# A fourth buffer for the full probabilities in a vision-transformer layer (wavelet tokenizer, causal attention, expert layer)

## Chip, cores and metric

One core of one Trainium2 chip runs the whole program. The metric is the device time of one execution in microseconds (us), as the median of several executions; lower is better. The engines are named as in the profile: PE is the matrix engine, ACT ScalarE, DVE VectorE, POOL GpSimd, SP the engine that issues most of the transfers.

## The reference, cut to what matters

Sixteen images of 256 x 256 numbers pass three stages: a wavelet split and merge with gates ("tok"), causal attention over 256 rows with 16 heads of 16 numbers each, and a layer of 16 experts that each take the best 32 rows of an image. The change lies in the attention:

```python
scores = (jnp.einsum('bqhd,bkhd->bhqk', q, k) + mask) * inv_scale
attn = jax.nn.softmax(scores, axis=-1)
out = jnp.einsum('bhqk,bkhd->bqhd', attn, v)
return out.reshape(b, s, h * hd)
```

```python
h = _L0_tok_ref(x, ...)
h = h + _L0_attn_ref(_layernorm(h, axis=-1), ...)
h = h + _L0_ffn_ref(_layernorm(h, axis=-1), ...)
```

## The kernel before

The program has two parts that run one after the other. `front` holds the wavelet stage, the attention and the router; `experts` holds the expert layer. Each engine has its own program, written out by hand, and semaphores tie the programs together.

The attention is a software pipeline over "ticks". An image takes 12 ticks, and each engine walks through the same ticks; in a tick it does what is due for several images at once, each a fixed number of ticks behind the first. `scores` (PE, offset 0) makes the scores of a pair of heads and `max_scores` (DVE) their row maxima; `exp_scores` (PE, offset `EX` = 22) makes the transposed scores again, with the negated maxima as two more rows of the contraction, in one of two PSUM banks `scoresT_ps`. These maxima go by way of memory: DVE writes `negmax_lo`, SP issues the transfer at L510, and `exp_scores` of an image begins only when it has landed. That transfer stands in SP's queue behind twelve loads of the head stacks of a later image, which start when DVE's `k_lo` of that image (L949) has been written out.

A tile of full probabilities, 128 x 512 numbers in 32-bit floats, takes these steps, twelve tiles an image and 192 in all:

1. ACT, tick t: `exps` takes the exponential of the PSUM bank into a buffer `probs_full` (`pf`).
2. ACT, tick t+1, right behind the exponential of the NEXT tile: `probs_hi` rounds the buffer to 16-bit floats (the high half).
3. POOL, tick t+1: `probs_lo` subtracts the high half from the full values (the low half), which frees the buffer.
4. PE, four to five ticks behind `exp_scores`: `times_v` multiplies both halves by the values.

There are three buffers, used in turn: the exponential of tile N waits until POOL has made the low half of tile N-3. Two semaphores count the low halves, `pb_done` for the first two tiles of a group of three and `pc_done` for the third. In the order of ACT's program:

```python
b, r = due(t, EX)
if b >= 0:
    exps(b, r)
b, r = due(t, EX + 1)
if b >= 0:
    probs_hi(b, r)
```

The other work of the same ticks that the prediction speaks of: on ACT `k_hi` (L814) and the copy of the router's hidden rows out of the bank `mix_a_ps` (L905), for which PE's projection of the values (L562 into `mix_a_ps`) waits; on DVE `k_lo` (L949), row maxima (L939, L943) and the layer norm's rows `hn` (L999); on POOL two small steps of the layer norm (L337, L339), a sum into `hacc` (L411) and two operations on the values (L404, L407).

Of the kernel before, what the change touches and what calls it, by code (L numbers as in the profile page):

```python
# [7 lines left out]
ACT = mybir.ActivationFunctionType  # L8
# [8 lines left out]
P = 128  # L17
# [22 lines left out]
def build_program(nc, x, Wa, ba, Wd1, bd1, Wd2, bd2, Wd3, bd3, Wq, bq, Wk, bk, Wv, bv, rw1, rw2, w1, w2, w3, out):  # L40
# [18 lines left out]
    with ExitStack() as ctx:  # L59
        sb = lambda n, s, d=F32: ctx.enter_context(nc.sbuf_tensor(n, s, d))  # L60
        ident = sb("ident", [P, P])
        rh = sb("router_hidden", [P, B * S])
        with ExitStack() as early:
            sbe = lambda n, s, d=F32: early.enter_context(nc.sbuf_tensor(n, s, d))
            xr0 = sbe("x_rows0", [P, 4, D])
            W0 = [[sbe(f"w{m + 1}_{x}0", [P, 1024], F32R) for x in ("hi", "lo")] for m in range(3)]
            sel = selection_tiles(sbe, S, E, CAP)
            sel.xr0, sel.W0, sel.raw = xr0, W0, [sbe(f"w_raw{m}", [P, 1024]) for m in range(3)]

        with ExitStack() as mid:  # L70
            sbm = lambda n, s, d=F32: mid.enter_context(nc.sbuf_tensor(n, s, d))
            qf = [sbm("q_hi", [P, 2, S], F32R), sbm("q_lo", [P, 2, S], F32R)]
            WT = {}
            for m in "qkv":
                WT[m] = [sbm(f"W{m}T_hi", [P, KT, D], F32R), sbm(f"W{m}T_lo", [P, KT, D], F32R)]
            kf = [sbm("k_hi", [P, 2, S], F32R), sbm("k_lo", [P, 2, S], F32R)]
            xT = [sbm("xT_hi", [P, 2, S], F32R), sbm("xT_lo", [P, 2, S], F32R)]
            hn1 = sbm("hn1", [P, 2, D])
            vf = sbm("v_rest", [P, 2, D])
            QS0, KS0 = sbm("q_stack0", [P, J, 2, S], F32R), sbm("k_stack0", [P, J, S], F32R)  # L80
            V10 = sbm("v_ones0", [P, 2, H, 3 * HD + 1], BF16)
            hacc = sbm("hacc", [P, NT, D])
            identb = sbm("identb", [P, P], BF16)
            maskS = sbm("maskS", [P, 1, P], BF16)
            maskT = sbm("maskT", [P, 1, P], BF16)
            front(nc, x, Wa, ba, [Wd1, Wd2, Wd3], [bd1, bd2, bd3], Wq, Wk, Wv, bq, bk, bv, rw1, WT, hacc, rh, q_dram, k_dram, hn_dram,
                  out, ident, identb, h_dram, maskS, maskT, (qf, kf, xT, hn1, vf, QS0, KS0, V10), rw2, (w1, w2, w3), sel, (B, S, D, H, HD, E, CAP))
        experts(nc, rh, sel, w1, w2, w3, hn_dram, out, ident, (B, S, D, E, F, CAP))
# [80 lines left out]
def front(nc, x, Wa, ba, Wd, bd, Wq, Wk, Wv, bq, bk, bv, rw1, WT, hacc, rh, q_dram, k_dram, hn_dram, out, ident, identb, h_dram, maskS,  # L169
          maskT, shared, rw2, wexp, sel, dims):  # L170

    B, S, D, H, HD, E, CAP = dims
    J = H // 2
    NT = B * S // P
    NB = 12
# [9 lines left out]
    with ExitStack() as ctx:  # L185
        sb = lambda n, s, d=F32: ctx.enter_context(nc.sbuf_tensor(n, s, d))
# [3 lines left out]
        shift = sb("log_2048", [P, 1])  # L190
# [11 lines left out]
        with ExitStack() as first:  # L202
# [11 lines left out]
            bias = tb("bias", [P, 10])  # L214
# [25 lines left out]
        hn2T = sb("hn2T", [P, 2, S])  # L240
        PT0 = [[sb(f"probs_k0_{x}_{i}", [P, 4, S], F16) for x in range(2)] for i in range(3)]
        PT1 = [[sb(f"probs_k1_{x}_{i}", [P, 4, P], F16) for x in range(2)] for i in range(3)]
        pf = [sb(f"probs_full{i}", [P, 512]) for i in range(3)]
        SR = [ps(f"scores_ps{i}", [P, 512]) for i in range(2)]
        TR = [ps(f"scoresT_ps{i}", [P, 512]) for i in range(2)]
        OP = ps("out_ps", [P, 512])
# [38 lines left out]
        A, V, G = nc.scalar, nc.vector, nc.gpsimd  # L285
# [10 lines left out]
        def probs(b, x, n):  # L296

            g, y = n // 3, n % 3
            r = (NG * b + g) % 3
            return PT1[r][x][:] if y == 2 else PT0[r][x][:, 2 * y:2 * y + 2, :]  # L300
# [24 lines left out]
        def _(g):  # L325
# [15 lines left out]
            def probs_lo(b, n):  # L341
                N = NB * b + n
                g.wait_ge(pa_done, N + 1)
                G.tensor_tensor(probs(b, 1, n), pf[N % 3][:].rearrange("p (a q) -> p a q", a=4 if n % 3 == 2 else 2),  # L344
                                probs(b, 0, n), ALU.subtract).then_inc(pc_done if n % 3 == 2 else pb_done, 1)

            def tile(t):
# [7 lines left out]
            def ticks(t0, t1):  # L355
                for t in range(t0, t1):
# [42 lines left out]
                    if b >= 0:  # L399
                        probs_lo(b, r)  # L400
# [387 lines left out]
        def _(act):  # L788

            def exps(b, n):  # L790
                N = NB * b + n
                act.wait_ge(st_ps, N + 1)
                if N >= 3:
                    B0, n0 = divmod(N - 3, NB)
                    if n % 3 == 2:
                        act.wait_ge(pc_done, NG * B0 + n0 // 3 + 1)
                    else:
                        act.wait_ge(pb_done, 8 * B0 + 2 * (n0 // 3) + n0 % 3 + 1)
                A.activation(pf[N % 3][:], TR[n % 2][:], ACT.Exp, bias=shift[:], scale=float(HD) ** -0.5).then_inc(exp_done, 1)  # L799

            def probs_hi(b, n):
                N = NB * b + n
                act.wait_ge(exp_done, N + 1)
                if n % 3 == 0 and N // 3 >= 3:
                    act.wait_ge(o_ps, N // 3 - 2)
                A.activation(probs(b, 0, n), pf[N % 3][:].rearrange("p (a q) -> p a q", a=4 if n % 3 == 2 else 2),  # L806
                             ACT.Copy).then_inc(pa_done, 1)

            def parts_hi(b, m, bank, full, dst, sent, done):
# [23 lines left out]
            def ticks(t0, t1):  # L833
                for t in range(t0, t1):
# [29 lines left out]
# [5 lines that stand above are left out]
# [658 lines left out]
```

## Time and profile before

| | us |
|---|---|
| median of 3 runs | 1122.88 (1122.46 to 1124.04) |
| the profiled execution's own time | 1127.43 |
| its span, first to last instruction | 1125.6 |
| PE busy in the span | 987.4 (88%) |
| POOL busy | 733.0 (65%) |
| DVE busy | 681.8 (61%) |
| ACT busy | 590.8 (52%) |

A busy share is a mean over stages with different limits. The probabilities are made from 185.6 us (the first exponential) to 526.8 us (the end of the last low half); the expert part begins with PE's first transposes at 542.60 us. Times in the text are us from the start of the span.

### The profile page before, as it was taken

The page shows a single profiled execution, that of the slowest core. Times are in us where ns is not written, and L with a number is a line of the kernel's source. Part 1 is how long each engine was busy: PE and PEld are TensorE (multiplying, and loading weights), DVE is VectorE, ACT ScalarE, POOL GpSimd, SP SyncE. Part 2 cuts the span into 40 slices and gives each one's busy share as a digit, 9 for nine tenths or more (in the row PEclk, how much of TensorE's full clock was granted, in tenths as well). Part 3 has the DMA queues.
Part 4 walks back from the last instruction along what each step waited for, and adds up shares of the span by engine and source line. Part 5 has one row for each costly group of instructions (what it writes and reads, how often), then busy time and mean ns, then how long its engine had stood idle before and what let it go on. Part 6 is the DMA issues. An engine that isn't in the chain of part 4 may idle for free.

```text
span 1125.6 us, 19279 instructions
## 1 busy us (share of the span) xinstructions
PE 987.4 (88%) x7000; PEld 821.7 (73%) x7000; DVE 681.8 (61%) x1505; ACT 590.8 (52%) x1108; POOL 733.0 (65%) x667
## 2 busy tenths in 40 slices
PE   0536986999999989887799999999999999999996
PEld 0213465778778777664688888888888888888885
DVE  5868655899999877666654453454534445344441
ACT  0112223888888887788354444454444544445442
POOL 4454234898998878798377566575665756657554
PEclk9968898999999999897899999999999999999999
DMA  8223688879979967621344655554455544555333
GB/s 223 75 75 110 134 197 135 131 154 148 156 149 149 147 127 146 93 88 38 104 108 72 146 93 104 117 103 109 90 107 118 102 109 89 109 117 99 75 52 38
DMA packets 105951, 127.62 MB, mean 113 GB/s; under 512 B 12288, under 2 KB 92160, under 8 KB 104832
## 3 DMA queue, kind: packets, MB, share of 16 engines
q1 hardware_dynamic: 81280, 92.81, 38.3%
q0 software_dynamic: 24576, 33.57, 18.3%
q8 instruction: 56, 0.92, 0.4%
q14 instruction: 39, 0.32, 0.1%
HBM read 79.67 MB, written 46.14 MB: 112 GB/s over the span
## 4 chain that ended last, share of the span: by engine, by line
PE 47%; POOL 1%; DVE 1%; issue 1%; ACT 0%; DMA 0%; POOLq 0%; DVEq 0%; ACTq 0%
PE y_ps L1378 15%; PE gate_ps L1356 15%; PE value_ps L1356 15%; PE xT_ps L1339 2%; POOL out L1311 1%; POOL x_rows L1301 0%; DVE hidden_lo L1460 0%; DMA x_rows<-normed_scratch,slot_row 0%; DVE xg_lo L1456 0%; DVE top_index L129 0%; DVE top_index_f L1491 0%; DVE hidden L1470 0%; ACT L1421 0%; DVE top L125 0%; DVE work L131 0%
## 5 line engine op out<-in xcount | busy, mean ns | idle before, releaser
L1311 POOL DMA_INDIRECT out<-y_rows,slot_row x128 | 204.9, 1601 | 175.4 <-ACT y_rows L1414 145.0
L1470 DVE TENSOR_TENSOR hidden<-silu_g,value_ps 128x512 f32<-128x512 f32 x128 | 88.0, 688 | 296.2 <-PE value_ps L1356 162.8
L344 POOL TENSOR_TENSOR probs_k<-probs_full,probs_k 128x512 f16<-128x512 f32 x192 | 222.1, 1166 | 51.5 <-ACT probs_k L806 49.2
L1421 ACT ACTIVATE silu_g<-gate_ps 128x512 f32<-128x512 f32 x128 | 76.5, 598 | 273.6 <-PE gate_ps L1356 273.6
L799 ACT ACTIVATE probs_full<-scoresT_ps,log 128x512 f32<-128x512 f32 x192 | 131.0, 683 | 70.7 <-PE scoresT_ps L603 45.5
L1301 POOL DMA_INDIRECT x_rows<-normed_scratch,slot_row x124 | 136.8, 1103 | 42.4 <-issue 37.2
L1378 PE MATMUL y_ps<-w_hi,hidden_hi 128*128 128x256 f32 x512 | 144.9, 283 | 1.2 <-DVE hidden_lo L1460 1.1
L1378 PE MATMUL y_ps<-w_hi,hidden_lo 128*128 128x256 f32 x512 | 144.6, 282 | 0.0
L1378 PE MATMUL y_ps<-w_lo,hidden_hi 128*128 128x256 f32 x512 | 144.5, 282 | 0.0
L806 ACT ACTIVATE probs_k<-probs_full 128x512 f16<-128x512 f32 x192 | 119.5, 623 | 0.0
L1356 PE MATMUL gate_ps<-xg_hi,w_hi 128*128 128x512 f32 x256 | 103.7, 405 | 1.2 <-DVE xg_lo L1456 1.2
L943 DVE TENSOR_REDUCE row_max<-scores_ps 128x2 f32<-128x512 f32 x128 | 85.1, 669 | 28.9 <-PE scores_ps L587 28.9
L1356 PE MATMUL gate_ps<-xg_lo,w_hi 128*128 128x512 f32 x256 | 101.0, 394 | 0.0
L1356 PE MATMUL gate_ps<-xg_hi,w_lo 128*128 128x512 f32 x256 | 100.9, 394 | 0.0
L1356 PE MATMUL value_ps<-xg_hi,w_lo 128*128 128x512 f32 x256 | 100.7, 393 | 0.0
L1356 PE MATMUL value_ps<-xg_hi,w_hi 128*128 128x512 f32 x256 | 100.6, 393 | 0.0
L1356 PE MATMUL value_ps<-xg_lo,w_hi 128*128 128x512 f32 x256 | 100.5, 393 | 0.0
L1378 PEld LDWEIGHTS y_ps<-w_hi,hidden_hi 128*128 128x128 f32 x512 | 97.3, 190 | 2.9 <-DVE hidden_lo L1460 1.6
L1378 PEld LDWEIGHTS y_ps<-w_lo,hidden_hi 128*128 128x128 f32 x512 | 97.3, 190 | 1.3
L1378 PEld LDWEIGHTS y_ps<-w_hi,hidden_lo 128*128 128x128 f32 x512 | 97.3, 190 | 0.0
L1406 ACT ACTIVATE hidden_hi<-hidden 128x512 fp32r<-128x512 f32 x128 | 80.2, 626 | 18.0 <-DVE hidden L1470 18.0
L1460 DVE TENSOR_TENSOR hidden_lo<-hidden,hidden_hi 128x512 fp32r<-128x512 f32 x128 | 89.1, 696 | 0.1
(232 smaller groups left out, 2373.3 us busy)
## 6 DMA issues: line engine op xcount, KB each, us to landing
w_raw<-in_L_ffn_w SPq DMA_DIRECT2D x48, 512.0 KB, 4.1
q_stack<-q_scratch SPq DMA_DIRECT2D x96, 128.0 KB, 4.9
k_stack<-k_scratch SPq DMA_DIRECT2D x96, 128.0 KB, 7.9
x_tile<-in_x SPq DMA_DIRECT2D x4, 1024.0 KB, 5.1
h_scratch<-rec_tile SPq DMA_DIRECT2D x4, 1024.0 KB, 3.9
hacc<-h_scratch SPq DMA_DIRECT2D x4, 1024.0 KB, 5.5
q_scratch<-q_hi SPq DMA_DIRECT2D x16, 256.0 KB, 2.2
q_scratch<-q_lo SPq DMA_DIRECT2D x16, 256.0 KB, 2.5
```

The source lines that it names most:

```text
L344: G.tensor_tensor(probs(b, 1, n), pf[N % 3][:].rearrange("p (a q) -> p a q", a=4 if n % 3 == 2 else 2), probs(b, 0, n), ALU.subtract).then ...
L799: A.activation(pf[N % 3][:], TR[n % 2][:], ACT.Exp, bias=shift[:], scale=float(HD) ** -0.5).then_inc(exp_done, 1)
L806: A.activation(probs(b, 0, n), pf[N % 3][:].rearrange("p (a q) -> p a q", a=4 if n % 3 == 2 else 2), ACT.Copy).then_inc(pa_done, 1)
L943: V.tensor_reduce(m[:, 1, 2 * j:2 * j + 2], SR[n % 2][:].rearrange("p (a k) -> p a k", a=2), AX.X, ALU.max).then_inc(s_max, 1)
L1301: G.indirect_dma_start(out=xr[U % 2][:, j, :], out_offset=None, in_=hn_dram, in_offset=bass.IndirectOffsetOnAxis(ap=sel.idx[:, c, j, e:e + ...
L1311: G.indirect_dma_start(out=rows, out_offset=bass.IndirectOffsetOnAxis(ap=sel.idx[:, c, j, e:e + 1], axis=0), in_=ys[U % 2][:, j, :], in_of ...
L1356: ins = pe.matmul(bank[ft % 2][:], w[m][wi][:, kt * F + ft * P:kt * F + (ft + 1) * P], xg[U % 2][xi][:, kt, :], start=(n == 0), stop=(n == 5))
L1378: ins = pe.matmul(YP[st // 2][:, st % 2, :], hp[hi_][:, ft, st * P:(st + 1) * P], w[2][wi][:, ft * D:(ft + 1) * D], start=(ft == 0 and st ...
L1406: A.activation(hp[0][:, ft, :], hf[ft % 2][:], ACT.Copy).then_inc(hh_done, 1)
L1421: A.activation(sg[ft % 2][:], GP[ft % 2][:], ACT.Silu).then_inc(silu_done, 1)
L1460: V.tensor_tensor(hp[1][:, ft, :], hf[ft % 2][:], hp[0][:, ft, :].bitcast(F32), ALU.subtract).then_inc(hl_done, 1)
L1470: V.tensor_tensor(hf[ft % 2][:], sg[ft % 2][:], VP[ft % 2][:], ALU.mult).then_inc(hf_done, 1)
```

## The change

The list of buffers for the full probabilities gets a fourth member, and the three functions that use it count modulo 4 in place of 3. The exponential of tile N then waits for the low half of tile N-4, and which of the two counting semaphores it waits for follows from the position of tile N-4 in its group. No instruction is added, removed or moved on any engine. The new buffer takes 2 KB in each partition.

```diff
-        pf = [sb(f"probs_full{i}", [P, 512]) for i in range(3)]
+        pf = [sb(f"probs_full{i}", [P, 512]) for i in range(4)]
...
-                G.tensor_tensor(probs(b, 1, n), pf[N % 3][:].rearrange("p (a q) -> p a q", a=4 if n % 3 == 2 else 2),
+                G.tensor_tensor(probs(b, 1, n), pf[N % 4][:].rearrange("p (a q) -> p a q", a=4 if n % 3 == 2 else 2),
                                 probs(b, 0, n), ALU.subtract).then_inc(pc_done if n % 3 == 2 else pb_done, 1)
...
             def exps(b, n):
                 N = NB * b + n
                 act.wait_ge(st_ps, N + 1)
-                if N >= 3:
-                    B0, n0 = divmod(N - 3, NB)
-                    if n % 3 == 2:
+                if N >= 4:
+                    B0, n0 = divmod(N - 4, NB)
+                    if n0 % 3 == 2:
                         act.wait_ge(pc_done, NG * B0 + n0 // 3 + 1)
                     else:
                         act.wait_ge(pb_done, 8 * B0 + 2 * (n0 // 3) + n0 % 3 + 1)
-                A.activation(pf[N % 3][:], TR[n % 2][:], ACT.Exp, bias=shift[:], scale=float(HD) ** -0.5).then_inc(exp_done, 1)
+                A.activation(pf[N % 4][:], TR[n % 2][:], ACT.Exp, bias=shift[:], scale=float(HD) ** -0.5).then_inc(exp_done, 1)
...
-                A.activation(probs(b, 0, n), pf[N % 3][:].rearrange("p (a q) -> p a q", a=4 if n % 3 == 2 else 2),
+                A.activation(probs(b, 0, n), pf[N % 4][:].rearrange("p (a q) -> p a q", a=4 if n % 3 == 2 else 2),
                              ACT.Copy).then_inc(pa_done, 1)
```

This is ACT's program around `k_hi` and the copy at L905 in the middle of the attention, before the change. The first row is the exponential of an image's first tile; `pb_done` is the count that POOL's low halves of the first two tiles of a group raise, `pc_done` that of the third:

```order
L799 ACTIVATE probs_full0<-scoresT_ps0,log_2048 128x512 [waits a_pb_done,a_st_ps]
L806 ACTIVATE probs_k1_0_1<-probs_full2 128x512 [waits a_exp_done]
L814 ACTIVATE k_hi<-mix_b_ps,bqk 128x256 [waits a_k_written,a_k_ps]
L814 ACTIVATE k_hi<-mix_b_ps,bqk 128x256
L799 ACTIVATE probs_full1<-scoresT_ps1,log_2048 128x512 [waits a_pb_done,a_st_ps]
L806 ACTIVATE probs_k0_0_2<-probs_full0 128x512 [waits a_o_ps,a_exp_done]
L905 ACTIVATE router_hidden<-mix_a_ps 128x256 [waits a_rh_ps]
L799 ACTIVATE probs_full2<-scoresT_ps0,log_2048 128x512 [waits a_pc_done,a_st_ps]
```

The same place of ACT's program with the change:

```order
L799 ACTIVATE probs_full0<-scoresT_ps0,log_2048 128x512 [waits a_pc_done,a_st_ps]
L806 ACTIVATE probs_k1_0_1<-probs_full3 128x512 [waits a_exp_done]
L814 ACTIVATE k_hi<-mix_b_ps,bqk 128x256 [waits a_k_written,a_k_ps]
L814 ACTIVATE k_hi<-mix_b_ps,bqk 128x256
L799 ACTIVATE probs_full1<-scoresT_ps1,log_2048 128x512 [waits a_pb_done,a_st_ps]
L806 ACTIVATE probs_k0_0_2<-probs_full0 128x512 [waits a_o_ps,a_exp_done]
L905 ACTIVATE router_hidden<-mix_a_ps 128x256 [waits a_rh_ps]
L799 ACTIVATE probs_full2<-scoresT_ps0,log_2048 128x512 [waits a_pb_done,a_st_ps]
```

No row has moved; the buffer of a row and the count for which an exponential waits are all that differ.

## Rows read from the trace of the kernel before

**Rows 1.** The page, costliest groups: busy, mean ns | idle before, its releaser

```profile
L344 POOL TENSOR_TENSOR probs_k<-probs_full,probs_k 128x512 f16<-128x512 f32 x192 | 222.1, 1166 | 51.5 <-ACT probs_k L806 49.2
L799 ACT ACTIVATE probs_full<-scoresT_ps,log 128x512 f32<-128x512 f32 x192 | 131.0, 683 | 70.7 <-PE scoresT_ps L603 45.5
```

**Rows 2.** Sums by window: busy us of each engine, PEclk, DMA share, GB/s

```profile
300.00:325.00 25.00, 23.37 (x263) 19.80 (x263) 23.01 (x61) 21.43 (x42) 22.14 (x23) 1.00 0.91 148
420.00:424.00 4.00, 4.00 (x36) 3.26 (x36) 2.17 (x6) 2.08 (x5) 3.38 (x5) 0.52 0.39 131
500.00:526.00 26.00, 18.67 (x191) 11.97 (x190) 16.96 (x71) 22.62 (x40) 24.09 (x25) 0.87 0.10 32
```

**Rows 3.** Waits from 185 to 530 us: us in total, times, longest

```profile
ACT probs_full L799 <- POOL probs_k L344: 23.0, 37, 1.2
...
PE mix_a_ps L562 <- ACT router_hidden L905: 5.1, 10, 0.6
...
PE scoresT_ps L608 <- ACT probs_full L799: 4.3, 4, 1.7
PE scoresT_ps L601 <- ACT probs_full L799: 3.9, 7, 2.6
```

**Rows 4.** Timeline of ACT, 353 to 357 us: start, length, [idle before <-releaser]

```profile
353.93 0.69 ACT L799 ACTIVATE probs_full<-scoresT_ps,log 128x512 f32<-128x512 f32 x1 [0.88 <-POOL probs_k L344]
...
355.75 0.69 ACT L799 ACTIVATE probs_full<-scoresT_ps,log 128x512 f32<-128x512 f32 x1
...
356.84 0.39 ACT L905 ACTIVATE router_hidden<-mix_a_ps 128x256 f32<-128x256 f32 x1
```

**Rows 5.** Timeline of PE at the same place, and one image later

```profile
352.78 0.48 PE L601 MATMUL scoresT_ps<-q_stack,k_stack 98*128 98x512 f32 x1
353.10 0.28 PE L603 MATMUL scoresT_ps<-maskT,identb 128*128 128x256 bf16 x1
...
355.18 0.28 PE L603 MATMUL scoresT_ps<-maskT,identb 128*128 128x256 bf16 x1
...
357.38 0.36 PE L562 MATMUL mix_a_ps<-WvT_hi,xT_hi 128*128 128x256 f32 x1 [0.61 <-ACT router_hidden L905]
...
379.44 0.36 PE L562 MATMUL mix_a_ps<-WvT_hi,xT_hi 128*128 128x256 f32 x1 [0.35 <-ACT router_hidden L905]
```

**Rows 6.** Timeline of DVE and PE in an early image

```profile
228.76 0.88 DVE L949 SCALAR_TENSOR_TENSOR k_lo<-mix_b_ps,bqk,k_hi 128x256 fp32r<-128x256 f32 x2 [0.56 <-ACT k_hi L814]
233.64 0.55 PE L578 MATMUL scores_ps<-k_stack,q_stack 96*128 96x128 f32 x3 [0.79 <-DVE row_max L939]
```

**Rows 7.** Timeline of POOL, 493 to 522 us

```profile
493.90 2.33 POOL L344 TENSOR_TENSOR probs_k<-probs_full,probs_k 128x512 f16<-128x512 f32 x2 [0.21 <-ACT probs_k L806]
...
511.18 2.27 POOL L344 TENSOR_TENSOR probs_k<-probs_full,probs_k 128x512 f16<-128x512 f32 x2 [0.26 <-ACT probs_k L806]
513.72 2.28 POOL L344 TENSOR_TENSOR probs_k<-probs_full,probs_k 128x512 f16<-128x512 f32 x2 [0.26 <-ACT probs_k L806]
...
521.14 1.16 POOL L344 TENSOR_TENSOR probs_k<-probs_full,probs_k 128x512 f16<-128x512 f32 x1 [0.26 <-ACT probs_k L806]
```

**Rows 8.** Timeline of ACT, 512 to 514 us

```profile
512.43 0.69 ACT L799 ACTIVATE probs_full<-scoresT_ps,log 128x512 f32<-128x512 f32 x1 [0.21 <-POOL probs_k L344]
513.02 0.62 ACT L806 ACTIVATE probs_k<-probs_full 128x512 f16<-128x512 f32 x1
```

**Rows 9.** The negated maxima: median us to landing, SP's issue, PE's wait in another image

```profile
q_stack<-negmax_lo SPq DMA_DIRECT2D x15, 16.0 KB, 9.0
...
343.26 0.59 SPq L510 DMA_DIRECT2D q_stack<-negmax_lo  x1
...
375.08 0.50 PE L601 MATMUL scoresT_ps<-q_stack,k_stack 98*128 98x512 f32 x1 [0.78 <-DMA q_stack<-negmax_lo]
```

**Rows 10.** Timeline of DVE: the layer norm's rows at two places

```profile
348.55 2.08 DVE L999 TENSOR_SCALAR hn<-hacc,mean_var,rstd 128x256 f32<-128x256 f32 x2
...
413.15 0.73 DVE L999 TENSOR_SCALAR hn<-hacc,mean_var,rstd 128x256 f32<-128x256 f32 x2
```

## The prediction, made before the changed kernel was run

> **What bounds the kernel now.** I read the page first. It shows that the low half on POOL costs 1166 ns and the exponential on ACT 683 ns, 192 of each, and that both engines wait for others in these groups [rows 1]. A wait on an engine matters only where it reaches the chain that ends last, so I then read the sums by window. In the middle of the attention no engine has room: PE is busy 23.4 of 25 us, DVE 23.0, POOL 22.1, ACT 21.4, and the transfer engines 0.91 of the time. From 500 to 526 us the picture is another: POOL is busy 24.1 of 26 us, PE only 18.7 [rows 2]. The expert part starts when the first part is done and is not touched; whatever the attention gains or loses passes to the end.
>
> Third, the list of waits. The wait that the change attacks is there: ACT waits for POOL before an exponential 37 times, 23.0 us in all. PE waits for an exponential only 11 times, 8.2 us, and the longest of these, 2.6 us, stands behind a block of other ACT work at 410 to 415 us. So most of the 23.0 us are not passed on directly. There is a second way, though: PE waits 5.1 us in ten pieces for the copy at L905, which stands on ACT behind the late exponentials [rows 3]. Fourth, the timelines of the engines, where I followed each late exponential to whoever was waiting.
>
> **The change, part by part.** It adds, removes and moves no instruction. All it does is that an exponential of tile N no longer waits for the low half of N-3 but for that of N-4, which POOL ends one tile, about 1.1 us, earlier (2.27 us for two of them [rows 7]). The longest wait of this kind is 1.2 us [rows 3], so nearly all 37 go. What each is worth:
>
> *The middle.* The exponential at 353.93 began 0.88 us after ACT was free. PE had its bank ready at 353.10 + 0.28 = 353.38, so with the wait gone it can begin at 353.41, 0.52 us earlier. Behind it, ACT's row of a copy, two `k_hi` and the next exponential at 355.75 has no gap [rows 4]. That next one cannot gain all of it: its bank is ready at 355.18 + 0.28 = 355.46 [rows 5], so it starts at 355.49, a gain of 0.26. The copy at L905 at 356.84 moves by the same 0.26, and PE's wait of 0.61 at 357.38 becomes 0.35. The trace checks this by itself: one image later the exponential was not held by POOL (PE came late there, by a transfer), and the same wait at 379.44 is 0.35 [rows 5]. The ten waits divide so: six of 0.59 to 0.63 (at 272, 294, 315, 336, 357 and 401 us) and four of 0.35 to 0.37 make the 5.1 us [rows 3]. The six should shorten by 0.25 each. For the one at 357 the next image starts when its maxima land, at 375.08 [rows 9], and only about 0.1 us is kept, because DVE's `k_lo`, from which that transfer's chain starts, moves by little more. Sum: 5 x 0.25 + 0.1 = 1.35 us.
>
> The other ACT waits for POOL in the same images, one in each, end before an exponential after which ACT again waits for PE; they are worth nothing.
>
> *The early images.* At 228.76 DVE had waited 0.56 us for `k_hi`, which stood behind an exponential that POOL held up, and DVE then ran without a gap to the row maximum for which PE waited 0.79 us at 233.64 [rows 6]. The exponential can come about as much earlier as the one at 353.93, 0.52 us, and so can all of this: 0.5 us.
>
> *The tail.* From 500 us on POOL has gaps of 1.9 us in 26 [rows 2]; its own work sets the pace. Its remaining waits close a loop of this kind: the low half that starts at 511.18 is done after 1.16 us, at 512.34; the exponential starts at 512.43; behind it comes the copy of the tile before, 513.02 + 0.62 = 513.64; and POOL goes on at 513.72 [rows 7, 8]. That is 1.38 us from one low half's end to the start of the next but one, while the one between fills 1.12. The rest, 0.26 us, is idle. With four buffers the same loop spans two low halves, 2.24 us, which is more than 1.38, so the idle time goes. There are nine such waits between 493.90 and 521.14 [rows 7], of 0.19 to 0.27 us, 2.18 us together. I take 2.1, since one of them stands behind a chain of ACT's own. ACT can supply the tiles: it is busy 22.6 us where POOL is busy 24.1 [rows 2]. The last low half leads to the last image's attention, layer norm, router and gathers without other work that could be late, so the shift arrives at the end.
>
> Sum: 0.5 + 1.35 + 2.1 = 3.95, say 4.0 us. From below, the gain could be nothing, if a shift in the middle is absorbed and the tail finds another limit; from above, all of the 5.1 us at L905, POOL's whole idle time of 1.9 us from 500 us on, the three tail waits before that (0.6) and 0.5 early make 8 us. I stay near the lower middle, because every term has a row that bounds it. Against the profiled execution's own time, 1127.43, this gives 1123.4. That execution is 4.55 us above the median of the runs; the same difference from the median gives 1122.88 - 4.0 = 1118.9 us.
>
> **A rule that speaks against it.** The `hn` pair on DVE took 0.73 us where POOL was idle and 2.08 us where POOL was busy [rows 10], so POOL's work can hold DVE up. At 348.55 the pair is on the way to PE and already at its long form, so the change has nothing to worsen there, and in the tail POOL is busy with or without the change. The Trainium skill says in "SBUF — State Buffer", section "Who interferes with whom", that the port pair that DVE and GpSimd share is locked for a whole instruction, and that whichever comes second waits; by that rule a POOL that starts earlier may block DVE more often. The two rows agree with it.
>
> **The rivals.**
>
> *Transfers hold the middle (chance 0.22).* The maxima of an image take 9.0 us to land: issued at 343.26, they are there at about 352.3, and PE uses them at 352.78 [rows 5, 9]. There is half a microsecond of room there, and none at 375.08, where PE waits 0.78 us. Their chain starts at `k_lo`, which gains at most 0.1 us an image. If the images are paced by it, the middle's 1.35 us and part of the early 0.5 are lost: gain 2.1 to 2.4 us, 1120.6. For it: the transfer share of 0.91. Against: an image would have to shorten by more than the room, and it shortens by 0.25.
>
> *The transfers come later than before (0.07, the side of slower).* Each image that falls into the late case waits as at 375.08: 0.78 us and the 0.25 gained, about 1.0 us. Four more such images eat the gain; from seven on the kernel is over 0.2% slower, at 1125.9. Nothing in the change adds a transfer, but it moves all of them against each other.
>
> *PE's clock (within the ranges of the others).* From about 417 to 424 us the granted clock is near half, 0.52 in the sum, with PE busy all 4.00 us [rows 2], after PE's idle 2.6 us. Such a stretch costs half its length, some 3 us. One more or one fewer, because PE's gaps fall differently, moves the result by 1.5 to 3 us either way.
>
> *It does nothing (0.11).* All the waits for POOL are slack, and the loop in the tail is replaced by one through PE, which waits for exponentials too [rows 3]: 1122.9. Against: in the tail PE is busy only 18.7 of 26 us.
>
> *It gives more (0.10).* With POOL never in the way, ACT runs ahead and other waits on it go too: 5.5 to 8 us, 1116.
>
> **The numbers.** The forecast, a gain of 2.5 to 5.5 us, has 0.50; its own range is 1117.4 to 1120.4. The range for 8 times in 10 reaches from a gain of 6.1 to one of 0.6 us: 1116.8 to 1122.3. About 0.2%, 2.2 us, is what a measurement of this kernel can tell from no change. Faster by more than that: 0.50 + 0.10 and 0.06 of the first rival, 0.66; within it: the rest of that rival, nothing, and a little of the last, 0.28; slower 0.06.
>
> **What would show it.** Right: the waits of ACT for POOL before exponentials fall from 23.0 us to under 6, mostly in the tail; the waits of PE for L905 are 0.35 each, 3.5 in all; an image takes 21.0 in place of 21.3 us in the steady part; POOL's nine waits after 493 us are gone, and the last low half ends near 522.8 in place of 526.8. Wrong: PE's waits for the maxima grow by what the L905 waits lose (the transfers), the half-clock stretches change in number, `hn` pairs grow, or POOL keeps gaps in the tail with PE as their releaser.

## The result, and the profile after

| | median, us | lowest to highest, runs |
|---|---|---|
| before | 1124.17 | 1120.31 to 1127.86, 22 |
| with the change | 1120.60 | 1117.59 to 1126.27, 22 |

The ratio is 0.997, with a 95% interval from 0.9959 to 0.998: 3.4 us faster, between 2.2 and 4.6. The profiled execution took 1123.56 us (span 1121.8) where that of before took 1127.43 (span 1125.6). All of that difference is there when the expert part begins: its first transposes start at 538.84 us and not at 542.60.

The page of the profile first, costliest groups, the lines that answer to [rows 1]:

```profile
L344 POOL TENSOR_TENSOR probs_k<-probs_full,probs_k 128x512 f16<-128x512 f32 x192 | 221.6, 1167 | 48.3 <-ACT probs_k L806 46.4
L799 ACT ACTIVATE probs_full<-scoresT_ps,log 128x512 f32<-128x512 f32 x192 | 131.0, 682 | 66.7 <-PE scoresT_ps L603 60.0
```

The work is the same to about a nanosecond a row; only idle time differs. ACT idles almost as long as before (66.7 against 70.7 us), but now nearly all of it ends with PE. The waits from 185 to 530 us (total, times, longest) say it directly, beside [rows 3]:

```profile
ACT probs_full L799 <- PE scoresT_ps L603: 60.0, 61, 9.8
...
PE scoresT_ps L601 <- DMA q_stack<-negmax_lo: 11.9, 6, 7.3
...
PE mix_a_ps L562 <- ACT router_hidden L905: 3.6, 10, 0.4
...
ACT probs_full L799 <- POOL probs_k L344: 3.2, 4, 1.6
...
PE scoresT_ps L601 <- ACT probs_full L799: 2.9, 2, 2.6
```

ACT's waits for POOL fell from 23.0 to 3.2 us and PE's waits for L905 from 5.1 to 3.6. The middle, on ACT at the place of [rows 4]:

```profile
352.83 0.69 ACT L799 ACTIVATE probs_full<-scoresT_ps,log 128x512 f32<-128x512 f32 x1 [0.96 <-PE scoresT_ps L603]
...
354.91 0.69 ACT L799 ACTIVATE probs_full<-scoresT_ps,log 128x512 f32<-128x512 f32 x1
...
356.01 0.38 ACT L905 ACTIVATE router_hidden<-mix_a_ps 128x256 f32<-128x256 f32 x1
```

And PE at the same place, with the next image's start and copy, beside [rows 5, 9]:

```profile
352.17 0.49 PE L601 MATMUL scoresT_ps<-q_stack,k_stack 98*128 98x512 f32 x1 [0.34 <-DMA q_stack<-negmax_lo]
...
356.53 0.35 PE L562 MATMUL mix_a_ps<-WvT_hi,xT_hi 128*128 128x256 f32 x1 [0.36 <-ACT router_hidden L905]
...
373.83 0.51 PE L601 MATMUL scoresT_ps<-q_stack,k_stack 98*128 98x512 f32 x1 [0.37 <-DMA q_stack<-negmax_lo]
...
378.21 0.36 PE L562 MATMUL mix_a_ps<-WvT_hi,xT_hi 128*128 128x256 f32 x1 [0.35 <-ACT router_hidden L905]
```

The 0.61 at L562 has become 0.36, as the prediction had it. What it had only as a rival is there too: at 352.17 PE waits 0.34 us for the maxima, where before they landed half a microsecond ahead of it. The same wait is new at 267 us (0.49).

The tail on POOL, beside [rows 7]:

```profile
489.90 1.20 POOL L344 TENSOR_TENSOR probs_k<-probs_full,probs_k 128x512 f16<-128x512 f32 x1 [0.95 <-ACT probs_k L806]
491.27 2.28 POOL L344 TENSOR_TENSOR probs_k<-probs_full,probs_k 128x512 f16<-128x512 f32 x2 [0.17 <-ACT probs_k L806]
493.74 1.16 POOL L344 TENSOR_TENSOR probs_k<-probs_full,probs_k 128x512 f16<-128x512 f32 x1 [0.19 <-ACT probs_k L806]
495.08 1.16 POOL L344 TENSOR_TENSOR probs_k<-probs_full,probs_k 128x512 f16<-128x512 f32 x1 [0.19 <-ACT probs_k L806]
496.58 1.16 POOL L344 TENSOR_TENSOR probs_k<-probs_full,probs_k 128x512 f16<-128x512 f32 x1 [0.34 <-ACT probs_k L806]
...
508.33 5.64 POOL L344 TENSOR_TENSOR probs_k<-probs_full,probs_k 128x512 f16<-128x512 f32 x5 [0.22 <-ACT probs_k L806]
515.16 3.39 POOL L344 TENSOR_TENSOR probs_k<-probs_full,probs_k 128x512 f16<-128x512 f32 x3
519.58 3.43 POOL L344 TENSOR_TENSOR probs_k<-probs_full,probs_k 128x512 f16<-128x512 f32 x3
```

From the last image's first tiles on, low halves now follow each other five in a row where there were two. In the image before it (493.74 to 496.58) the waits are still there. On ACT, at the same place:

```profile
492.45 0.69 ACT L799 ACTIVATE probs_full<-scoresT_ps,log 128x512 f32<-128x512 f32 x1 [0.16 <-PE scoresT_ps L603]
...
495.30 0.69 ACT L799 ACTIVATE probs_full<-scoresT_ps,log 128x512 f32<-128x512 f32 x1 [0.30 <-PE scoresT_ps L603]
```

The exponentials there wait for PE: with the one loop open, another of nearly the same length closes.

**One profile holds more than the change.** PE's first `exp_scores` started at 184.50 us before, at 184.29 with the change, and between 178.3 and 183.3 in the eleven kernels below whose starts are in the table; that part of the program has no probabilities in it, and tail only and middle only (182.88, 182.51) do exactly the same work up to there as before, so one span stands some 2 us from another for no reason of the change's. In the kernels with the K loads moved (experiments 6 to 9) this start is no neutral point: the maxima of the first image stand behind K loads too, and PE's wait for them there is 3.5 to 4.9 us, and 1.8 with all of the K loads moved, where the other kernels of the table show 5.1 to 7.3. The table leaves that part of their gain out. I read the attention from that start, in five stretches between PE's first `exp_scores` rows of images 0, 10, 13, 14 and 15 and the end of the last low half:

| kernel | image 0 at | 0 to 10 | 10 to 13 | 13 to 14 | 14 to 15 | 15 to end | sum |
|---|---|---|---|---|---|---|---|
| before | 184.50 | 211.6 | 70.5 | 21.0 | 16.9 | 22.25 | 342.3 |
| the change | 184.29 | 210.6 | 68.4 | 20.8 | 17.7 | 21.20 | 338.7 |
| tail only | 182.88 | 211.2 | 68.6 | 20.9 | 17.7 | 21.22 | 339.6 |
| middle only | 182.51 | 210.0 | 68.7 | 20.8 | 17.1 | 22.26 | 338.9 |
| split, 3 buffers | 181.50 | 211.4 | 67.0 | 20.7 | 17.7 | 22.26 | 339.1 |
| split, 4 buffers | 182.12 | 207.8 | 66.1 | 20.6 | 16.6 | 20.75 | 331.9 |
| new order, 3 buffers | 180.91 | 207.8 | 67.6 | 20.5 | 16.7 | 20.39 | 333.0 |
| new order, 4 buffers | 183.25 | 211.2 | 69.0 | 20.7 | 16.2 | 20.39 | 337.4 |
| new order, 2 buffers | 182.63 | 211.7 | 69.4 | 21.7 | 18.6 | 22.56 | 343.9 |
| new order, split, 3 buffers | 180.88 | 203.2 | 62.5 | 19.7 | 16.3 | 20.34 | 322.0 |
| new order, split, 4 buffers | 180.36 | 202.7 | 62.5 | 19.1 | 16.7 | 20.45 | 321.4 |
| new order, all K loads late, 3 | 178.31 | 205.1 | 61.7 | 20.3 | 17.0 | 20.31 | 324.3 |
| split, L905 first, 3 buffers | 180.37 | 206.6 | 64.8 | 21.1 | 18.1 | 22.24 | 332.8 |

The stretch from image 10 to 13 shows the trap: the change took 2.1 us less there, but so did "tail only", in which those images wait as before. Every kernel of the table took less there than the profile of before; it is what differs between executions, and not the change. One kernel has such a difference in its first stretch: "split, 3 buffers" alone runs at half clock for 3.4 us from 232 us on, so the split is compared from image 3 on below.

### The profile page after: what moved, and what is told of

Read it like the earlier page. It is cut to its first block, busy times and chain, and to the rows that moved or that the text cites. A ratio compares the mean times of both kernels' runs of the same rounds, so it can differ in the third digit from the quotient of the medians.

```text
span 1121.8 us, 19278 instructions
## 1 busy us (share of the span) xinstructions
PE 987.3 (88%) x7000; PEld 822.9 (73%) x7000; DVE 681.4 (61%) x1505; ACT 589.8 (53%) x1108; POOL 732.5 (65%) x667
## 4 chain that ended last, share of the span: by engine, by line
PE 48%; POOL 1%; DVE 1%; issue 1%; ACT 0%; DMA 0%; POOLq 0%; DVEq 0%
PE y_ps L1378 15%; PE gate_ps L1356 15%; PE value_ps L1356 15%; PE xT_ps L1339 2%; POOL out L1311 1%; POOL x_rows L1301 0%; DVE hidden_lo L1460 0%; DMA x_rows<-normed_scratch,slot_row 0%; DVE xg_lo L1456 0%; DVE top_index L129 0%; DVE top_index_f L1491 0%; DVE hidden L1470 0%; ACT L1421 0%; DVE top L125 0%; DVE work L131 0%
## 5 line engine op out<-in xcount | busy, mean ns | idle before, releaser
L1311 POOL DMA_INDIRECT out<-y_rows,slot_row x128 | 205.1, 1603 | 175.9 <-ACT y_rows L1414 146.0
L799 ACT ACTIVATE probs_full<-scoresT_ps,log 128x512 f32<-128x512 f32 x192 | 131.0, 682 | 66.7 <-PE scoresT_ps L603 60.0
L806 ACT ACTIVATE probs_k<-probs_full 128x512 f16<-128x512 f32 x192 | 119.7, 624 | 0.0
```

Source lines behind the costliest of these rows:

```text
L799: A.activation(pf[N % 4][:], TR[n % 2][:], ACT.Exp, bias=shift[:], scale=float(HD) ** -0.5).then_inc(exp_done, 1)
L806: A.activation(probs(b, 0, n), pf[N % 4][:].rearrange("p (a q) -> p a q", a=4 if n % 3 == 2 else 2), ACT.Copy).then_inc(pa_done, 1)
L1311: G.indirect_dma_start(out=rows, out_offset=bass.IndirectOffsetOnAxis(ap=sel.idx[:, c, j, e:e + 1], axis=0), in_=ys[U % 2][:, j, :], in_of ...
```

## The experiments

All ratios are to the kernel before, timed beside it on the same chip; microseconds are the ratio times 1123. Different experiments ran on different chips, so two of them are compared by their ratios, and the difference of two ratios is uncertain by some 3 us. "The copy" is ACT's high half (L806) unless L905 is named. Line numbers of kernels with the split are higher by 3.

**1 and 2. The fourth buffer in one part of the images alone.** Both have the four buffers; the wait is the old one (three tiles back) in the other part.

```diff
-                    B0, n0 = divmod(N - 4, NB)
+                    B0, n0 = divmod(N - (3 if N < 14 * NB else 4), NB)      # tail only
+                    B0, n0 = divmod(N - (4 if N < 14 * NB else 3), NB)      # middle only
```

> Four buffers, but an exponential of the first fourteen images still waits for the low half of three tiles before; only images 14 and 15 use the fourth buffer. Theory 1 (the prediction's two loops; the fourth buffer is worth about 1.9 us up to image 13 and about 2.1 us in the tail): 2.1 us less than the kernel before, ratio 0.998, and the waits of PE for the copy at L905 stay at about 5.1 us. Rival (the transfers of the maxima hold the middle, all of the gain is the tail's): the whole gain of 3.5 us, ratio 0.997. Rival (the tail is worth nothing, the gain is the middle's or chance of the clock): no difference, 1.000.

> The reverse: the fourth buffer is used up to image 13, and the exponentials of images 14 and 15 wait for the low half of three tiles before. Theory 1: 1.5 to 1.9 us less than the kernel before, ratio 0.9985; PE's waits for L905 at 0.35 each, 3.6 us in all; POOL's waits of 0.26 us from 500 us on are back. Rival (transfers hold the middle): 0 to 0.5 us, ratio 1.000. Rival (the tail is worth nothing): the whole 3.5 us, 0.997.

Measured: tail only 0.9987 (0.9972 to 1.0002), 1.5 us; middle only 0.9983 (0.997 to 0.9995), 1.9 us. Their sum is the change's 3.4, within intervals of some 1.5 us to either side each. The waits of tail only, 185 to 530 us:

```profile
ACT probs_full L799 <- POOL probs_k L344: 19.1, 29, 1.3
...
PE mix_a_ps L562 <- ACT router_hidden L905: 4.9, 10, 0.6
```

and of middle only:

```profile
ACT probs_full L799 <- POOL probs_k L344: 6.7, 11, 2.0
...
PE mix_a_ps L562 <- ACT router_hidden L905: 3.5, 10, 0.4
```

PE's waits for L905 follow the buffer in the middle, and nothing else. In the tail, POOL in middle only:

```profile
503.16 2.35 POOL L344 TENSOR_TENSOR probs_k<-probs_full,probs_k 128x512 f16<-128x512 f32 x2 [0.26 <-ACT probs_k L806]
505.76 2.28 POOL L344 TENSOR_TENSOR probs_k<-probs_full,probs_k 128x512 f16<-128x512 f32 x2 [0.26 <-ACT probs_k L806]
508.31 2.28 POOL L344 TENSOR_TENSOR probs_k<-probs_full,probs_k 128x512 f16<-128x512 f32 x2 [0.26 <-ACT probs_k L806]
```

The waits of 0.26 are back, and the last image takes 22.26 us against 21.22 in tail only, as before and after differ (22.25, 21.20). So the buffer is worth 1.05 us in the last image, in these two pairs. It gained nothing in the image before; both kernels with it took 0.6 to 0.8 us longer there. The rivals that put all of the gain in one part are unlikely by the times but not excluded: 0.997, itself uncertain by 0.001, lies just outside the interval of tail only and at the edge of that of middle only. What speaks against them is the waits: each half of the images loses its own.

**3. Two buffers.** `N % 2` in the three places and `divmod(N - 2, NB)`.

> Two buffers. Theory 1: the loop runs low half of N-2, exponential of N, copy of N-1, low half of N-1, and holds one low half only: 0.09 + 0.69 + 0.62 + 1.16 = about 2.56 us a tile, 31 us an image in place of 21.3; 150 us more than before, near 1275 us, with ACT waiting for POOL at nearly every exponential. Rival (the order of ACT's rows does not matter, only POOL's and PE's work does): under 20 us more.

Measured: 1275.8 us, one run. POOL in the steady part:

```profile
349.01 1.16 POOL L344 TENSOR_TENSOR probs_k<-probs_full,probs_k 128x512 f16<-128x512 f32 x1 [1.38 <-ACT probs_k L806]
351.55 1.15 POOL L344 TENSOR_TENSOR probs_k<-probs_full,probs_k 128x512 f16<-128x512 f32 x1 [1.38 <-ACT probs_k L806]
```

A low half starts every 2.54 us, where 2.56 was worked out from the same loop as the tail's, and the kernel takes 153 us more, as the theory had it; the rival had under 20. The 1.38 us that POOL idles is the loop's path through ACT: with three buffers one low half (1.12) lies beside it and 0.26 stays open, with two none does.

**4. Three buffers, and the copy (the high half) ahead of the next exponential.** The new order of two blocks in ACT's program, buffers as before:

```diff
+                    b, r = due(t, EX + 1)
+                    if b >= 0:
+                        probs_hi(b, r)
                     b, r = due(t, EX)
                     if b >= 0:
                         exps(b, r)
-                    b, r = due(t, EX + 1)
-                    if b >= 0:
-                        probs_hi(b, r)
```

> Three buffers, but in ACT's program the copy (high half) of a tile stands ahead of the next tile's exponential in place of behind it. Theory 1: the copy no longer stands behind a waiting exponential, so POOL gets the next tile 0.7 us earlier and the tail's loop opens without a fourth buffer: POOL's waits of 0.26 us after 500 us go, 2 us less. In the middle each exponential of which the bank is ready comes 0.6 us later, but the waits for POOL go as well: between 1 us less and 1 us more there; in all 1 to 3 us less than before. Rival (the buffer itself is needed): POOL's waits stay, no gain, or up to 5 us more where PE waits for exponentials that come later.

Measured: 0.9923 (0.9904 to 0.9943), 8.7 us less, where the theory had 1 to 3. The tail went as expected, 20.39 us for the last image. The surprise is the middle, where images 7 and 8 start 20.68 us apart:

```profile
325.91 0.50 PE L601 MATMUL scoresT_ps<-q_stack,k_stack 98*128 98x512 f32 x1 [0.48 <-DMA q_stack<-negmax_lo]
...
346.59 0.50 PE L601 MATMUL scoresT_ps<-q_stack,k_stack 98*128 98x512 f32 x1 [0.49 <-DMA q_stack<-negmax_lo]
```

The view of ACT shows why: the copy at L905 now stands right behind the exponential, with the high half behind it, so it comes about half a microsecond earlier.

```profile
307.98 0.69 ACT L799 ACTIVATE probs_full<-scoresT_ps,log 128x512 f32<-128x512 f32 x1
308.57 0.38 ACT L905 ACTIVATE router_hidden<-mix_a_ps 128x256 f32<-128x256 f32 x1
308.83 0.63 ACT L806 ACTIVATE probs_k<-probs_full 128x512 f16<-128x512 f32 x1
```

PE's waits for L905 in the middle are gone, and the waits for the maxima have taken their place, eleven of them:

```profile
PE scoresT_ps L601 <- DMA q_stack<-negmax_lo: 12.3, 11, 4.9
```

That gave two questions: is L905 all of it (9), and what is under the maxima (6 to 8)?

**5. The new order with four and with two buffers.**

> Four buffers and the copy of a tile ahead of the next tile's exponential. With three buffers this order left 2.1 us of ACT's waits for POOL and gave 8.4 us. Theory (the order of the two rows on ACT is what matters, the buffer only slackens a loop that the order had tightened): the same as with three buffers within 1.5 us, ratio 0.992. Rival (buffer and order add up): another 3 us less, 0.989.

> Two buffers and the copy ahead of the next exponential. Theory: the loop is exponential, copy, low half, 0.69 + 0.62 + 1.16 and about 0.15 of hand-over = 2.6 us, but it holds two tiles, 1.3 us each, 15.7 us an image, less than PE's 21; where other rows of ACT stand between, a tile is late. I expect between 1115 and 1135 us, 140 us or more below the two buffers in the old order (1275.8). Rival (two buffers are too few in any order): above 1200 us.

Measured: four buffers 0.9953 (0.9935 to 0.9971), so 3 us slower than three; two buffers 1.0017 (1.0002 to 1.0032), 1123.7 us, 152 below the two buffers in the old order. So two buffers in the new order are within 0.3% of three in the old. The loss with four was in neither theory; it is at the edge of what can be told, since the intervals of 0.9953 and 0.9923 overlap. Of PE's waits in the attention only one is clearly longer than with three:

```profile
PE scoresT_ps L601 <- DMA q_stack<-negmax_lo: 17.3, 11, 4.9
```

with a single wait of 3.04 us at 394.44, and the maxima's median time to landing 9.4 us against 8.7.

**6. Half of the K loads behind the maxima ("split"), old order, four and three buffers.** Three of the six loads of an image's K stack go two ticks later, behind the transfer of the maxima in SP's queue; nothing is added or removed. The function `stacked` takes the halves to load as one more argument, and the call at `KP + 7` stands right behind the maxima's transfer in SP's program (which carries them straight from the engines' buffer into the head stacks, not by way of memory):

```diff
-            def stacked(b, dram, stack, done, parts):
+            def stacked(b, dram, stack, done, parts, halves=(0, 1)):
...
-                for a in range(2):
+                for a in halves:
...
+                    b, r = due(t, KP + 7)
+                    if r == 0:
+                        stacked(b, k_dram, KS, k_written, (0, 0, 1), (1,))
...
                     b, r = due(t, KP + 5)
                     if r == 0:
-                        stacked(b, k_dram, KS, k_written, (0, 0, 1))
+                        stacked(b, k_dram, KS, k_written, (0, 0, 1), (0,))
```

> Four buffers as in the change, and three of the six loads of the K stacks of an image are issued behind the transfer of the maxima in place of ahead of it, so that the maxima land 3 to 5 us earlier and no longer at PE's heels. Theory (the transfers of the maxima took back part of the fourth buffer's gain in the middle): PE's waits for the maxima at 267, 352, 374 and 441 us in the changed kernel (0.3 to 0.5 us each) go, images of 21.0 us throughout, 1 to 2 us less than the changed kernel, ratio to the kernel before 0.996. Rival (those waits were slack that another wait replaces at once): as the changed kernel, 0.997. Rival (the K stacks become late for the scores): PE waits for the stacks, 2 us or more above.

> Three buffers in the old order of ACT's rows, and half of the K loads of an image behind the maxima: the partner of the same split with four buffers, which took 0.9904 of the kernel before. The difference of the two is what the fourth buffer is worth with the transfers out of its way. Theory (the transfers took back a part of the buffer's gain): images of 21.26 us in the middle with waits of 0.6 us for the copy at L905, against 21.0 with four buffers, ratio 0.995, so that the buffer is worth 4 to 5.5 us here in place of 3.4. Rival (the two add up): 0.9935, a difference of 3.4 us. Rival (the split takes away what the buffer was good for): under 2 us of difference, 0.991.

Measured: four buffers 0.9904 (0.9889 to 0.9919), 10.8 us; three 0.9937 (0.9916 to 0.9959), 7.1 us. The split is worth some 7 us with either, where the forecast for four buffers was 1 to 2. With four buffers the maxima land after 7.0 us and not 8.6: 1.6 us earlier and not 3 to 5, and yet at least 1.2 us before PE needs them in images 1 to 12. Image 8 with three buffers, then with four, from 7's start to its own:

```profile
329.04 0.48 PE L604 MATMUL scoresT_ps<-q_stack,k_stack 98*128 98x512 f32 x1
...
350.33 0.48 PE L604 MATMUL scoresT_ps<-q_stack,k_stack 98*128 98x512 f32 x1
```

```profile
326.87 0.48 PE L604 MATMUL scoresT_ps<-q_stack,k_stack 98*128 98x512 f32 x1
...
347.89 0.48 PE L604 MATMUL scoresT_ps<-q_stack,k_stack 98*128 98x512 f32 x1
```

21.29 and 21.02 us, and so in every image from 3 to 10 (21.28 to 21.33, and 21.00 to 21.04). This is the forecast's 21.3 and 21.0, undisturbed. From the start of image 3 to that of image 10 the buffer is worth 1.9 us in the split (149.0 to 147.1); without the split the same stretch went from 149.5 to 149.2 with the change and to 148.5 in middle only, 0.3 and 1.0 us. Tail only, which in these images does what the kernel before does, took 150.1, so the yardstick itself moves by 0.6 us, and the gains are 0.3 to 0.9 and 1.0 to 1.6. The profiles thus suggest that the transfers took back a part of the middle's gain, of a size that they don't settle. In the timed runs the two add up (3.7 us, with some 3 us of uncertainty on that difference, against 3.4); they don't tell the theories apart. The split's own 7 us lie elsewhere. One part is the wait of 3.0 us for the maxima at 463 us, of which 0.4 is left: with four buffers that image takes 19.2 us where it took 21.9. Another stands ahead of the table's first column, PE's wait for the first image's maxima, before and with three buffers and the split:

```profile
184.50 0.79 PE L601 MATMUL scoresT_ps<-q_stack,k_stack 98*128 98x512 f32 x1 [7.23 <-DMA q_stack<-negmax_lo]
```

```profile
181.50 0.80 PE L604 MATMUL scoresT_ps<-q_stack,k_stack 98*128 98x512 f32 x1 [4.81 <-DMA q_stack<-negmax_lo]
```

**The tail, a third pair.** The two kernels of the split tell more of the tail than experiments 1 and 2. The last image takes 22.26 us with three buffers and 20.75 with four, the one before it 17.7 and 16.6. POOL in the last image, with three buffers and then with four:

```profile
504.98 2.28 POOL L344 TENSOR_TENSOR probs_k<-probs_full,probs_k 128x512 f16<-128x512 f32 x2 [0.26 <-ACT probs_k L809]
```

```profile
494.75 10.20 POOL L344 TENSOR_TENSOR probs_k<-probs_full,probs_k 128x512 f16<-128x512 f32 x9
```

That is 1.5 and 1.1 us, 2.6 in the two images in which the prediction had 2.1, against 1.05 and a loss of 0.8 without the split. In these two profiles the half-clock stretch does not lengthen in the image before the last (mean granted clock 1.00 there with three buffers, 0.95 with four); in the last image it is 0.85 and 0.92, so a part of the 1.5 can be the clock's.

**7. New order and split together, three and four buffers.**

> Three buffers, the copy ahead of the next exponential, and half of the K loads behind the maxima. With the new order alone PE waited for the maxima eleven times, 12.3 us, and an image of the middle took 20.7 us. Theory (the transfers are what binds then): those waits fall under 6 us and the kernel takes 3 us less than with the new order alone, ratio 0.990. Rival (another limit stands right behind, PE at 24 of 25 us busy): less than 1 us, 0.992.

> Four buffers, the copy ahead of the next exponential, and the split of the K loads. With three buffers and the same two edits: 0.9837. In the new order a fourth buffer made the kernel 3 us slower, with PE's waits for the maxima at 17.3 us in place of 12.3. Theory (that loss was a matter of when transfers land): with the split it goes, and four buffers equal three within 1 us, 0.984. Rival (the fourth buffer itself costs, by POOL's earlier work against DVE's): 2 to 4 us slower than three, 0.987.

Measured: three 0.9837 (0.9822 to 0.9853), 1103.25 us, 9.7 us below the new order alone where the theory had 3; four 0.9804 (0.9775 to 0.9833), 1102.02 us, 22 us below the kernel before. With three buffers the waits for the maxima fell from 12.3 to 1.1 us. The fourth buffer no longer costs, which speaks for the transfers and against POOL's earlier work as the cause of the 3 us that it lost in the new order. DVE's rows say the same: `hn` took 930 ns with three buffers there and 920 with four. The fourth buffer brings at most a little either: with three buffers ACT waits 4.5 us for POOL, with four 0.3, and PE's waits for exponentials are almost the same (7.4 and 6.7 us).

**8. All six K loads behind the maxima, new order, three buffers.** The call at `KP + 5` moves to `KP + 7` whole.

> Three buffers, the copy ahead of the next exponential, and all six K loads of an image behind the maxima, not three. Theory: the maxima land still earlier, which is worth nothing more, while the K stacks land some 5 us later; they had about 4 us of room before the scores, so PE waits for them by up to 1 us an image: 1103 to 1115 us. Rival (the stacks have room enough): 1103 us as with three of six.

Measured: 0.9812 (0.9774 to 0.9851), 1102.3 us. The rival was right: the stacks have room enough in every image but one, and whether three or six loads stand behind the maxima hardly matters to the time, although the maxima land after 4.7 us and not 7.4. The one wait of PE for a K stack:

```profile
182.75 1.11 PE L578 MATMUL scores_ps<-k_stack,q_stack 96*128 96x128 f32 x4 [3.09 <-DMA k_stack<-k_scratch]
```

PE's first wait for the maxima, just ahead of it, is 1.8 us and not 4.2, so the one about cancels the other.

**9. Only L905 moved.** Split, three buffers, old order; the copy of the router's hidden rows stands ahead of the high half (L872 in this kernel).

```diff
+                    b, r = due(t, RT + 1)
+                    if r == 0:
+                        act.wait_ge(rh_ps, b + 1)
+                        A.activation(rh[:, b * S:(b + 1) * S], MA[:, 0, :], ACT.Copy).then_inc(rh_done, 1)
                     b, r = due(t, EX + 1)
                     if b >= 0:
                         probs_hi(b, r)
...
-                    b, r = due(t, RT + 1)
-                    if r == 0:
-                        act.wait_ge(rh_ps, b + 1)
-                        A.activation(rh[:, b * S:(b + 1) * S], MA[:, 0, :], ACT.Copy).then_inc(rh_done, 1)
```

> Three buffers, half of the K loads behind the maxima, the old order of exponential and copy, and one row of ACT moved: the copy of the router's hidden rows (L905 of the kernel before, once an image) stands between the exponential and the high half, not behind the high half. No wait for POOL is touched. Its partner with the row at the old place took 0.9937, with images of 21.28 us and ten waits of PE for that copy, 6.6 us. Theory (in the middle an exponential's delay reaches PE only through this one copy, which then paces the image): the copy is done 0.5 us earlier, the waits for it fall from 6.6 to under 1.5 us, an image takes 20.7 us, and the kernel takes 4 to 6 us less than its partner, ratio 0.989, although ACT's waits for POOL stay above 20 us. Rival (ACT's waits for POOL are what the middle pays for, whatever stands behind them): no difference to the partner, 0.994.

Measured: 0.9895 (0.9872 to 0.9918), 1111.0 us, against 0.9937 and 1117.1 without it. Its waits, 185 to 530 us:

```profile
ACT probs_full L802 <- POOL probs_k L344: 25.8, 39, 1.5
...
PE mix_a_ps L565 <- ACT router_hidden L872: 0.6, 1, 0.6
```

ACT waits for POOL as much as ever, PE's waits for the copy went from 6.6 to 0.6 us, an image takes 20.77 us and not 21.28, and 4.7 us are gone (3.6 of them between the starts of images 3 and 10 in the profiles, 145.4 against 149.0). The last image stays at 22.24: this copy is worth nothing in the tail. This separates what the fourth buffer does in its two places.

## Why the prediction was right, and where its sizes were off

**The forecast of 4.0 us against 3.4 measured** (2.2 to 4.6). The mechanism held: two ways from POOL's buffer to the end, one through L905 and one through POOL's own loop. The single terms were less good than the sum, and that the sum came so near is partly luck: between the two profiles the attention shortened by 3.6 us, of which 2.1 lie in images 10 to 13, where tail only gained as much without the buffer.

**The middle, 1.35 us, L905 from 0.61 to 0.35.** Right in every figure that it names: ten waits of 0.35 and 0.36, 3.6 in all (3.5 forecast). Experiment 9 shows that this copy, not ACT's 23 us of waiting as such, is what paces an image. Less sure was the step from there to the end: of the 1.35 us the profiles show 0.3 (the change) and 1.0 (middle only) between images 3 and 10, against a yardstick that moves by 0.6, and 1.9 where the transfers are out of the way.

**The early 0.5 us.** In the profile PE's wait for the row maximum is at 232.91, 0.50 us in place of the 0.79 of [rows 6], so 0.3 and not 0.5. From image 0 to 3 the change took 0.7 us less than before and middle only 0.6, but tail only, in which the buffer does nothing there, took 1.0 less: single profiles can't settle this term, and it was not timed alone.

**The tail, 2.1 us.** By the profiles this is the term that was mis-sized for the change as it stands: 1.05 us in the last image, found alike in two pairs of kernels, and nothing in the one before. The times can't tell: tail only gained 1.5 us, anywhere from nothing to 3.1. The loop was read rightly, 1.38 against 1.12, as the two buffers prove (2.54 us a tile, 2.56 worked out), and its five waits of 0.26 us in the last image, 1.3 in all, shrank to 0.14 and 0.22. But the step counted nine waits as one kind. The four in the image before are 0.19 to 0.27 and look the same; there PE stands right behind POOL, and with the buffer the waits are 0.17, 0.19, 0.19 and 0.34, released by PE through ACT. The rival "the loop is replaced by one through PE" was right for that image. It is not a fixed property of the tail: with the split the same two images gave 2.6 us, at least what the prediction had, although the last waits there, 0.19, 0.18 and 0.34, are again for PE.

**The rival of the transfers** was half right. New waits of PE for the maxima appeared at 267 and 352 us (0.49 and 0.34), and the total hardly moved (12.0 to 11.9 us) only because those at 375, 444 and 467 us became shorter. The argument against it, an image would have to shorten by more than the half microsecond of room, was too simple: the room between landing and start differed from image to image before the change, 0.04 to 0.6 us in images 1 to 8, and shifts add up over images. "The transfers come later" did not happen in this change but, by the waits for the maxima (12.3 to 17.3 us), in experiment 5, at about 3 us.

**The clock.** The stretches of half clock moved. Between 405 and 430 us there is one of 6.8 us before and in middle only, and one of 3.4 us with the change and in tail only. In the image before the last it is the other way round; the sums by window of the kernel after are:

```profile
481.20:488.00 6.80, 6.64 (x43) 5.26 (x43) 3.75 (x13) 3.61 (x6) 6.31 (x12) 0.50 0.12 40
```

where before, the stretch covered only this:

```profile
485.00:488.40 3.40, 3.40 (x19) 2.44 (x20) 2.43 (x8) 3.06 (x6) 3.15 (x6) 0.54 0.21 72
```

The stretch runs 3.4 us longer, PE falls behind, and POOL's new wait of 0.95 us at 489.90 stands right behind it. Tail only has the same (0.99), middle only does not. Whether the buffer brings the longer stretch about or these are the odds of four profiles isn't settled: tail only has the stretches of the change and middle only those of before, in both places, but in tail only the one in the image before the last begins (480.7 us) before the fourth buffer is first used. It is the 0.8 us that the image before the last took more.

**What was to be seen.** Under 6 us of waits for POOL: 3.2. An image of 21.0 us: only in part. Of the seven images from 3 to 10 four take 20.99 to 21.06 us and three, those that end with a wait for the maxima at 267, 352 and 374 us, 21.62 to 21.77, so that the mean is 21.3 where it was 21.4; in the split all seven take 21.0. The last low half at 522.8: 523.0 (521.80 + 1.21), by the luck between images 10 and 13, without which it would be some 2 us later. All nine waits gone: no, five. `hn` pairs: 52 rows from 185 to 530 us, of 939 ns before and 940 after, so they did not grow. The loss that the rule of the Trainium skill ("SBUF — State Buffer", section "Who interferes with whom") would allow for earlier low halves does not show in this trace.

## What to carry to other kernels

A wait that a new buffer removes is worth only what stands behind it on the same engine and what somebody waits for: here one 0.4-us copy carried the middle, and with the transfers out of the way moving that copy alone gave 4.7 us and the fourth buffer 3.7, each to some 3 us. A loop through a ring of buffers can be computed from four durations, and the order of two rows on the engine between can open it as well as a buffer does; try the order first, it takes no memory. When waits of the same length stand in a row, look for each at who would be next, and measure from the start of the stretch in question, not over the whole span, but only if the edit does not move that start. One pair of profiles does not size a term: here the same buffer gave 1.05, 1.05 and 1.5 us in the last image and from a loss of 0.8 to a gain of 1.1 in the one before.

## What the runs showed of the hardware

A transfer of 16 KB, from one on-chip buffer to another, took 8.6 us to land (median, the change) behind twelve loads of 128 KB in one queue, 7.0 us with three of the twelve moved behind it, and 4.7 us with six (experiment 8), at the same bytes; moving three was worth 7 us of 1123. A kernel with a buffer more and the same instructions came out slower in the new order (0.9953 against 0.9923, intervals that just overlap) while PE waited longer for its transfers, and not with the transfers moved (0.9804 against 0.9837). The DVE pair `hn` of [rows 10] takes 0.73 us beside an idle POOL and 2.08 us beside a busy one, and did not grow with the fourth buffer.
